# Nine half tiles of the adjacency matrix held in SBUF over five products, the ring of passing tiles cut from 14 buffers to 5

## The chip, the core and the metric

The kernel runs as one program on one core of a Trainium2 chip. The metric is the device time of one execution in microseconds (us), as the median of several runs. The core has the engines PE (TensorE, matmul), DVE (VectorE), ACT (ScalarE), POOL (GpSimd) and SP (SyncE, which here only issues transfers), and 16 DMA engines that move data between HBM and SBUF.

## The reference, cut to what matters

Four graph layers follow each other on 6250 nodes and 100000 edges. The change touches only the last two. The third layer is two graph convolutions, the fourth three rounds of averaging over neighbours, so the same sum over edges is formed five times:

```python
# third layer, run twice (33 -> 64 and 64 -> 32 features); src/dst have the self loops in them
h = x @ W
msg = h[src] * (dinv[src] * dinv[dst])[:, None]
out = jax.ops.segment_sum(msg, dst, num_segments=n) + b
...
# fourth layer
for _ in range(3):
    summed = jax.ops.segment_sum(x[src], dst, num_segments=N)
    x = summed / denom
    final = final + x * scale
```

The kernel forms each such sum as a product of node rows (32 or 33 features) with an adjacency matrix of 6272 x 6272 counts in 16-bit floats, which it builds in HBM in an early stage.

## The kernel before, in words

The first two layers, the sort of the edges and the building of the adjacency matrix take the first 11960 us; the change does not touch them. Then an object of the class `Adjacency` does the five products, each a call of `hop`.

The matrix is cut into 49 row blocks of 128 rows and into two column halves of 3136 columns (`HALF`). One block of one half is a *tile*: 128 partitions x 3136 values, 802,816 bytes. A product uses the 98 tiles in a fixed order, first the 49 of the left half, then the 49 of the right; below they are numbered 0 to 97 within a product. For each tile PE does seven matmuls of 448 columns (L1253) that add into seven PSUM banks. After tile 48 and after tile 97 seven matmuls add the extra row (L1266), and DVE and ACT empty the banks into `turned_sums`. PE turns the sums back in four groups, `fold_group` (L1237): the first two groups lie inside the right half, after tiles 61 and 73, the last two behind tile 97.

The tiles stream through a ring of `RING` = 14 buffers. SP issues every load (`fetch`, L1103), one DMA for a tile, all on one queue. Ahead of the first product, `begin` issues the first 14 loads, which need no wait. Inside a product, SP first issues the write of the node rows into an HBM table (L1152, `tab`, needed by one small gather), and then goes through the loads in order: for the load number n it waits until the semaphore `tile_used` shows that the tile that held the buffer, n - 14, was used by its last matmul, and issues it. These are tiles 14 to 97 of this product and then tiles 0 to 13 of the next one, except in the last product. PE waits for the semaphore of the buffer before a tile's first matmul. What opens a product on PE is `rows_split` (L1177): DVE splits the rows into three 16-bit parts, and PE starts when the first half of the rows is split.

Between products lies other work on the same rows: two linear layers between products 0 and 1, a layer normalisation between 1 and 2, only the mean between 2 and 3 and between 3 and 4. Between `begin` and product 0 lies the load of one value per node (`xn<-in_node_vec`, L2742 and L2744), on SP's same queue, for which the program waits before it scales the rows (L2757). Products are numbered 0 to 4 below.

Of the kernel before, what the change touches and what calls it, by code (L numbers as in the profile page):

```python
# [17 lines left out]
def gnn_stack_kernel(nc, t, out, stop=None):  # L18
# [30 lines left out]
    HALF = NP // 2  # L49
    HB = 7  # L50
    HW_B = HALF // HB
    RING = 14
    SPARE = -(-NP * PITCH // (1 << 17)) * (1 << 17)

    ctx = ExitStack()
# [38 lines left out]
    with ctx:  # L94
# [995 lines left out]
        class Adjacency:  # L1090


            def __init__(self, st):
                self.ring = [sb(st, f"tile{b}", [P, HALF], F16) for b in range(RING)]
                self.extra = sb(st, "extra", [P, NP], F16)
                self.tile_in = [counted(f"tile_in{b}") for b in range(RING)]
                self.tile_used, self.hop_no = sem("tile_used"), 0

            def fetch(self, sp, n):
                half, t_ = divmod(n % (2 * NT), NT)  # L1100
                if n >= RING:
                    sp.wait_ge(self.tile_used, n - RING + 1)
                sp.dma_start(self.ring[n % RING][:, :], adj_rows[:, t_, half * HALF:(half + 1) * HALF]).then_inc(self.tile_in[n % RING].sem, 16)  # L1103

            def begin(self):

# [20 lines left out]
            def hop(self, rows, tab, got, last):  # L1127

                w = rows.shape[2]
                hop_no, n0 = self.hop_no, self.hop_no * 2 * NT  # L1130
                self.hop_no += 1
                cut = NT // 2
                per = 512 // w
# [1 line left out]
                with ExitStack() as st, nc.Block() as block:  # L1135
# [14 lines left out]
                    @block.sync  # L1150
                    def _(sp):
                        sp.dma_start(nodes_of(tab), rows[:, :, :]).then_inc(c.sem, 16)  # L1152
                        for n in range(n0 + RING, n0 + 2 * NT + (0 if last else RING)):
                            self.fetch(sp, n)

                    @block.gpsimd
                    def _(g):
# [72 lines left out]
                    @block.tensor  # L1230
                    def _(pe):
                        nv, na = (HB + 1) // 2, HB // 2

                        def fold_group(n, psum):
                            lo, hi = groups[n]
                            for t_ in range(lo, hi):
                                last_one = pe.matmul(psum[:, (t_ - lo) * w:(t_ - lo + 1) * w], turned[:, t_ * P:(t_ + 1) * P],  # L1237
                                                     fold[0:3 * w, 0, :], start=True, stop=True)
                            last_one.then_inc(folded.sem, 1)

                        for half in range(2):
                            for t_ in range(NT):
                                n = n0 + half * NT + t_
                                if half == 0 and t_ in (0, cut):
                                    pe.wait_ge(split.sem, split.base + 1 + (t_ == cut))
                                pe.wait_ge(self.tile_in[n % RING].sem, 16 * (n // RING + 1))
                                for b in range(HB):
                                    if half == 1 and t_ == 0:
                                        if b % 2 == 0:
                                            pe.wait_ge(emptied_v.sem, emptied_v.base + b // 2 + 1)  # L1250
                                        else:
                                            pe.wait_ge(emptied_a.sem, emptied_a.base + b // 2 + 1)
                                    ins = pe.matmul(acc[0:3 * w, b, 0:HW_B], parts[:, t_, :, :].rearrange("p k f -> p (k f)"),  # L1253
                                                    self.ring[n % RING][:, b * HW_B:(b + 1) * HW_B], start=(t_ == 0), stop=False)
                                ins.then_inc(self.tile_used, 1)
                                if half == 1 and t_ == cut // 2:
                                    pe.wait_ge(split.sem, split.base + 3)
                                    fold_group(0, back)
                                if half == 1 and t_ == cut:
                                    pe.wait_ge(group_in.sem, group_in.base + 1)  # L1260
                                    fold_group(1, back)
                            if half == 0:
                                pe.wait_ge(split.sem, split.base + 4)
                            for b in range(HB):
                                lo = half * HALF + b * HW_B
                                pe.matmul(acc[0:3 * w, b, 0:HW_B], own_parts[:, :, :].rearrange("p k f -> p (k f)"),  # L1266
                                          self.extra[:, lo:lo + HW_B], start=False, stop=True).then_inc(full.sem, 1)
                        pe.wait_ge(emptied_v.sem, emptied_v.base + 2 * nv)
                        pe.wait_ge(emptied_a.sem, emptied_a.base + 2 * na)
                        pe.wait_ge(group_in.sem, group_in.base + 2)  # L1270
                        fold_group(2, back)
                        fold_group(3, acc[:, 0, :])
# [1625 lines left out]
```

## Time and profile before

| | |
|---|---|
| median of three runs | 13074.59 us (13068.18 to 13109.17) |
| profiled execution, its own time | 13095.35 us |
| span of its trace | 13093.6 us |
| busy: PE, DVE, ACT, POOL | 3414.1, 5561.3, 2474.4, 6757.8 us |
| first tile load issued | 11960.13 us from the start |
| product 0, first matmul | 12003.72 us |
| product 4, last tile's first matmul | 13055.14 us |

The page counts PE as busy where the trace has matmuls; times are from the start of the span. The share of an engine over the whole span says nothing here, since the change acts on the last 1130 us alone, so all that follows is read in that stretch. A DMA's time to landing runs from its issue on SP to the semaphore that says that all of it has arrived.

### The profile page before, as it was taken

Reading aid. Unit: us, or ns where it says so; the run is one execution under the profiler, and the core shown is the slowest. Engines: PE = TensorE matmul, PEld = TensorE weight load, DVE = VectorE, ACT = ScalarE, POOL = GpSimd, SP = SyncE. Lnnn points to the kernel's source line nnn. Section 1 sums busy time; section 2 is a strip of 40 time slices with the busy share of each in tenths; the row PEclk is TensorE's granted clock in tenths of the full one; section 3 lists DMA queues with packets and bytes.
Section 4 is the critical chain, followed back from the end, with each engine's and each line's share of the span. In section 5 each row is a group of like instructions: output and inputs, shape, how many; then the busy total and the mean of one; then the engine's idle time right before and its main releaser. Section 6 shows DMA issues by size and latency. Waiting matters only on the chain. (4 is left out here: it accounts for less than half of the span.)

```text
span 13093.6 us, 84697 instructions
## 1 busy us (share of the span) xinstructions
PE 3414.1 (26%) x19713; PEld 2106.6 (16%) x19713; DVE 5561.3 (42%) x6928; ACT 2474.4 (19%) x3593; POOL 6757.8 (52%) x6784
## 2 busy tenths in 40 slices
PE   2444301763333333302410000000100010005877
PEld 1222201331111111201410000000100010003544
DVE  7333385444444444202755432222322267774111
ACT  0222153332222222000200000111111134440000
POOL 0666575006666666374047765776677666651000
PEclk9555555885555555555755555555555555557899
DMA  6000022877777777100036642111111123335799
GB/s 266 3 2 3 12 93 70 334 297 228 241 235 234 235 235 237 26 0 0 0 102 188 179 123 27 35 32 32 31 33 34 29 61 95 95 97 168 316 384 363
DMA packets 587098, 1693.54 MB, mean 129 GB/s; under 512 B 267787, under 2 KB 322482, under 8 KB 568913
## 3 DMA queue, kind: packets, MB, share of 16 engines
q0 software_dynamic: 292720, 608.23, 18.3%
q1 hardware_dynamic: 230272, 722.30, 14.5%
q10 hardware_dynamic: 63952, 361.30, 7.4%
q8 instruction: 55, 0.90, 0.0%
q14 instruction: 99, 0.81, 0.0%
HBM read 1016.07 MB, written 675.24 MB: 129 GB/s over the span
## 5 line engine op out<-in xcount | busy, mean ns | idle before, releaser
L1987 POOL DMA_INDIRECT ring<-tab_gat,at x2352 | 2350.1, 999 | 934.5 <-issue 827.1
L710 POOL DMA_INDIRECT ring<-z_stn,at x1568 | 1517.1, 968 | 1489.7 <-POOLq L707 975.9
L710 POOL DMA_INDIRECT ring<-z_conv,at x784 | 791.8, 1010 | 885.6 <-POOLq L707 625.3
L564 POOL DMA_INDIRECT sorted<-rows,at x784 | 802.9, 1024 | 771.3 <-POOLq L562 536.1
L1507 PE MATMUL pair_acc<-pair_w,pair_cell 32*112 32x384 f32 (+1 forms) x1120 | 801.4, 885 | 1514.7 <-issue 634.3
L1086 POOL DMA_INDIRECT adj<-val_a,at_a x784 | 783.5, 999 | 338.9 <-issue 259.1
L2233 PE MATMUL acc<-spot,ones 128*128 128x128 f32 x6 | 2.3, 487 | 3532.6 <-PEq L1951 2323.3
L1253 PE MATMUL acc<-tile,parts 128*96 128x448 f16 (+1 forms) x3430 | 727.9, 361 | 254.6 <-DVE parts L1177 139.1
L1902 DVE COPY corner_banks<-w 128x56 f32 (+1 forms) x140 | 35.7, 255 | 1544.9 <-DMA ring<-z_stn,at 393.2
L2098 DVE COPY peak<-peak 128x6 f32<-128x6 f32 x112 | 21.7, 194 | 1566.5 <-DMA ring<-tab_gat,at 1520.2
L1507 PEld LDWEIGHTS pair_acc<-pair_w,pair_cell 32*112 32x112 f32 x1120 | 309.8, 295 | 2005.4 <-issue 2005.4
L2233 PEld LDWEIGHTS acc<-spot,ones 128*128 128x128 f32 x6 | 1.5, 311 | 3533.3 <-issue 3533.3
L882 PE MATMUL acc<-tail,hot 128*128 128x125 f32 (+2 forms) x294 | 67.8, 416 | 1885.8 <-PEq L880 1760.5
L1544 ACT COPY pair_block<-pair_acc 112x384 f32<-112x384 f32 (+1 forms) x896 | 380.8, 502 | 852.3 <-issue 414.6
L2134 DVE TENSOR_TENSOR_SCAN sums<-decay,sums 128x1176 f32<-128x1176 f32 (+1 forms) x112 | 517.4, 4619 | 29.0 <-issue 11.9
L1253 PEld LDWEIGHTS acc<-tile,parts 128*96 128x96 bf16 (+1 forms) x3430 | 402.6, 125 | 573.9 <-DMA tile<-adj 240.1
L2121 DVE TENSOR_TENSOR sums<-ring,weights_bank 128x1008 f32<-128x1008 f32 (+1 forms) x112 | 430.1, 3840 | 146.7 <-issue 114.3
L2022 ACT ACTIVATE weights_bank<-arg 128x168 f32<-128x168 f32 (+1 forms) x112 | 31.2, 279 | 2424.8 <-issue 1988.0
L1159 POOL DMA_INDIRECT own<-tab_gcn,ex_src x5 | 5.6, 1120 | 912.1 <-DMA tab_gcn<-hop 602.0
L2037 ACT COPY out_rows<-sums 128x1176 f32<-128x1176 f32 (+1 forms) x112 | 443.1, 3956 | 48.8 <-ACTq L2029 15.9
L1627 PE MATMUL planes<-wsb,turned 64*128 64x384 f32 (+1 forms) x1960 | 420.4, 535 | 74.5 <-PEq L1623 72.6
L1781 DVE TENSOR_TENSOR prod<-found,hot_hi 128x588 f32<-128x588 f32 x196 | 151.1, 771 | 619.3 <-remote 416.0
(468 smaller groups left out, 10003.3 us busy)
## 6 DMA issues: line engine op xcount, KB each, us to landing
tile<-adj SPq DMA_DIRECT2D x490, 784.0 KB, 21.4
z_stn<-block ACTq DMA_DIRECT2D x245, 800.0 KB, 4.8
z_conv<-pair_block ACTq DMA_DIRECT2D x224, 700.0 KB
run_gat<-out_rows SPq DMA_DIRECT2D x56, 1596.0 KB
adj<-zero SPq DMA_DIRECT2D x49, 1568.0 KB, 38.6
run_basis<-out_rows SPq DMA_DIRECT2D x28, 1750.0 KB
ring<-tab_gat,at POOLq DMA_INDIRECT x2352
run_gat<-out_rows SPq DMA_DIRECT2D x56, 672.0 KB
```

The source lines that it names most:

```text
L564: g.indirect_dma_start(out=dest, out_offset=bass.IndirectOffsetOnAxis(ap=at[b][:, k:k + 1], axis=0), in_=rows[b][:, k, :], in_offset=None) ...
L710: g.indirect_dma_start(out=view(bufs[b], k), out_offset=None, in_=table, in_offset=bass.IndirectOffsetOnAxis(ap=at[n][b][:, k:k + 1], axis ...
L1086: g.indirect_dma_start(out=adj, out_offset=bass.IndirectOffsetOnAxis(ap=at_a[:, k:k + 1], axis=0), in_=val_a[:, k:k + 1], in_offset=None). ...
L1253: ins = pe.matmul(acc[0:3 * w, b, 0:HW_B], parts[:, t_, :, :].rearrange("p k f -> p (k f)"), self.ring[n % RING][:, b * HW_B:(b + 1) * HW_ ...
L1507: last = pe.matmul(self.acc[g][0:self.nodes, n, 0:(hi - lo) * self.fo], self.cell[:, :], cols, start=True, stop=True)
L1544: last = a.copy(self.blocks[plane - slot][:, lo:hi, slot, :], self.acc[plane % 2][0:self.nodes, n, 0:(hi - lo) * self.fo].rearrange("p (u ...
L1627: ins = pe.matmul(self.acc[g][:, n, 0:(hi - lo) * self.fo], self.turned[rows, k, :], cols, start=True, stop=True)
L1781: v.tensor_tensor(prod[:, u * UN:(u + 1) * UN, :, :], found[n][:, :, 0:cols].rearrange("p j (d t) -> p j d t", d=D3), hot_hi[b][:, u * UN: ...
L1987: g.indirect_dma_start(out=ring[b][:, k, :], out_offset=None, in_=tab_gat, in_offset=bass.IndirectOffsetOnAxis(ap=at[b][:, k:k + 1], axis= ...
L2037: a.copy(out_rows[b][:, :, 0:n_sums], sums[b][:, :, :, :].rearrange("p h f j -> p j (h f)"))
L2121: v.tensor_tensor(sums[b][:, :, 1:per_head, :], val_of(ring[b]), ex.unsqueeze(2).to_broadcast([P, NH, width, ch]), ALU.mult)
L2134: v.tensor_tensor_scan(flat, decay[:, :, :, :].rearrange("p h f j -> p (h f j)"), flat, 0.0, ALU.mult, ALU.add).then_inc(dve_step, 1)
```

## The change

Nine tiles of the left half, numbers 0, 2, 4, ... 16, get buffers of their own (`held`). They are loaded once and stay there over all five products. The other 89 tiles of a product (`passing`) go through a ring of 5 buffers; 9 + 5 buffers take the space of the 14 before. `fetch` now counts passing tiles; on its first round it issues the load of a held tile just ahead of the passing tile that follows it, without a wait. Only a passing tile adds to `tile_used`, and PE waits for a held tile only in product 0. Over the five products SP issues 454 tile loads (9 + 5 x 89) where it issued 490 (5 x 98).

```diff
-    RING = 14
+    RING = 5
+    HELD = 9
...
-            def fetch(self, sp, n):
-                half, t_ = divmod(n % (2 * NT), NT)
-                if n >= RING:
-                    sp.wait_ge(self.tile_used, n - RING + 1)
-                sp.dma_start(self.ring[n % RING][:, :], adj_rows[:, t_, half * HALF:(half + 1) * HALF]).then_inc(self.tile_in[n % RING].sem, 16)
+                self.held = {2 * k: sb(st, f"held{k}", [P, HALF], F16) for k in range(HELD)}
+                self.held_in = {i: sem(f"held_in{i}") for i in self.held}
+                self.passing = [i for i in range(2 * NT) if i not in self.held]
+
+            def source(self, i):
+                half, t_ = divmod(i, NT)
+                return adj_rows[:, t_, half * HALF:(half + 1) * HALF]
+
+            def fetch(self, sp, f):
+                i = self.passing[f % len(self.passing)]
+                if f < len(self.passing) and i - 1 in self.held:
+                    sp.dma_start(self.held[i - 1][:, :], self.source(i - 1)).then_inc(self.held_in[i - 1], 16)
+                if f >= RING:
+                    sp.wait_ge(self.tile_used, f - RING + 1)
+                sp.dma_start(self.ring[f % RING][:, :], self.source(i)).then_inc(self.tile_in[f % RING].sem, 16)
...
-                        for n in range(n0 + RING, n0 + 2 * NT + (0 if last else RING)):
-                            self.fetch(sp, n)
+                        for f in range(f0 + RING, f0 + len(self.passing) + (0 if last else RING)):
+                            self.fetch(sp, f)
...
-                                n = n0 + half * NT + t_
+                                i = half * NT + t_
+                                if i in self.held:
+                                    tile = self.held[i]
+                                    if hop_no == 0:
+                                        pe.wait_ge(self.held_in[i], 16)
+                                else:
+                                    f = f0 + self.passing.index(i)
+                                    tile = self.ring[f % RING]
...
-                                pe.wait_ge(self.tile_in[n % RING].sem, 16 * (n // RING + 1))
+                                if i not in self.held:
+                                    pe.wait_ge(self.tile_in[f % RING].sem, 16 * (f // RING + 1))
...
-                                ins.then_inc(self.tile_used, 1)
+                                if i not in self.held:
+                                    ins.then_inc(self.tile_used, 1)
```

On SP, from the end of `begin` to the first loads of product 0, the kernel before has these rows (`tile_427` and `tile_428` are the last two of the 14 buffers, so tiles 12 and 13; `tile_415` is the first buffer again, tile 14):

```order
L1103 DMA tile_427<-adj 128x3136
L1103 DMA tile_428<-adj 128x3136
L1107 UNCONDITIONAL_BRANCH
L2735 UNCONDITIONAL_BRANCH [waits barrier_Pool_Activation_PE_DVE_SP_release]
L2742 DMA xn<-in_node_vec 128x48x1 [waits vec_zeroed]
L2744 DMA xn<-in_node_vec 106x1
L2732 UNCONDITIONAL_BRANCH [waits vec_load]
L1150 UNCONDITIONAL_BRANCH [waits barrier_Pool_Activation_PE_DVE_SP_release]
L1152 DMA tab_gcn<-xn 128x49x33
L1103 DMA tile_415<-adj 128x3136 [waits tile_used]
```

The same place on SP with the change (`held_425` is tile 8, `tile_419` tile 9, `held_426` tile 10, `tile_415` tile 11):

```order
L1110 DMA held_425<-adj 128x3136
L1113 DMA tile_419<-adj 128x3136
L1117 UNCONDITIONAL_BRANCH
L2754 UNCONDITIONAL_BRANCH [waits barrier_Pool_Activation_PE_DVE_SP_release]
L2761 DMA xn<-in_node_vec 128x48x1 [waits vec_zeroed]
L2763 DMA xn<-in_node_vec 106x1
L2751 UNCONDITIONAL_BRANCH [waits vec_load]
L1160 UNCONDITIONAL_BRANCH [waits barrier_Pool_Activation_PE_DVE_SP_release]
L1162 DMA tab_gcn<-xn 128x49x33
L1110 DMA held_426<-adj 128x3136
L1113 DMA tile_415<-adj 128x3136 [waits tile_used]
L1110 DMA held_427<-adj 128x3136
```

Ten tile loads, not 14, now stand ahead of the value per node, and the held tiles 10, 12, 14 and 16 stand behind the write of the table, among the loads of product 0.

On PE, the first tiles of product 1 before:

```order
L1253 MATMUL acc<-tile_415,parts 96x448 [waits tile_in0,rows_split]
L1253 MATMUL acc<-tile_415,parts 96x448 x6
L1253 MATMUL acc<-tile_416,parts 96x448 [waits tile_in1]
L1253 MATMUL acc<-tile_416,parts 96x448 x6
L1253 MATMUL acc<-tile_417,parts 96x448 [waits tile_in2]
L1253 MATMUL acc<-tile_417,parts 96x448 x6
```

And with the change, where ring buffers begin at the fifth since 89 is not a multiple of 5:

```order
L1271 MATMUL acc<-held_421,parts 96x448 [waits rows_split]
L1271 MATMUL acc<-held_421,parts 96x448 x6
L1271 MATMUL acc<-tile_419,parts 96x448 [waits tile_in4]
L1271 MATMUL acc<-tile_419,parts 96x448 x6
L1271 MATMUL acc<-held_422,parts 96x448 x7
L1271 MATMUL acc<-tile_415,parts 96x448 [waits tile_in0]
```

Up to tile 17 every second tile is a held one, and a ring buffer comes free once in two tiles.

## Rows read from the trace of the kernel before

**Rows 1.** DMA issues of the page: issuer, times, KB each, median us to landing

```profile
tile<-adj SPq DMA_DIRECT2D x490, 784.0 KB, 21.4
```

**Rows 2.** Timeline of PE in product 1: start us, duration us, instructions, [idle before]

```profile
12282.84 17.45 PE L1253 MATMUL acc<-tile,parts 128*96 128x448 f16 x78 [7.44 <-DVE parts L1177]
...
12331.17 1.52 PE L1253 MATMUL acc<-tile,parts 128*96 128x448 f16 x7 [0.41 <-DMA tile<-adj]
...
12452.82 1.52 PE L1253 MATMUL acc<-tile,parts 128*96 128x448 f16 x7 [0.42 <-DMA tile<-adj]
```

**Rows 3.** Windows: engines' busy us (count), then PE clock, DMA share, GB/s

```profile
12291.00:12296.00 5.00, 5.00 (x29) 3.23 (x27) 0.83 (x5) 0.00 (x0) 0.00 (x0) 1.00 0.97 361
...
12331.00:12456.00 125.00, 103.65 (x510) 57.53 (x510) 4.76 (x9) 2.63 (x6) 0.00 (x0) 1.00 1.02 417
```

**Rows 4.** Single tile loads at product 1's start, then 18 together: ns to issue, starts, landing

```profile
L1103 SPq DMA_DIRECT2D tile<-adj x1: 320/320/320, 12285.7 to 12285.7; - x1
DMA to landing us min/median/max: 4.3/4.3/4.3
...
L1103 SPq DMA_DIRECT2D tile<-adj x1: 319/319/319, 12289.5 to 12289.5; - x1
DMA to landing us min/median/max: 6.9/6.9/6.9
...
L1103 SPq DMA_DIRECT2D tile<-adj x18: 319/320/320, 12288.2 to 12310.7; - x18
DMA to landing us min/median/max: 4.4/11.4/16.5
```

**Rows 5.** First and last tile of products 2, 3 and 4 on PE's timeline

```profile
12494.94 35.38 PE L1253 MATMUL acc<-tile,parts 128*96 128x448 f16 x174 [28.80 <-DVE parts L1177]
...
12664.92 1.52 PE L1253 MATMUL acc<-tile,parts 128*96 128x448 f16 x7 [0.40 <-DMA tile<-adj]
...
12688.09 32.10 PE L1253 MATMUL acc<-tile,parts 128*96 128x448 f16 x153 [9.43 <-DVE parts L1177]
...
12860.02 1.52 PE L1253 MATMUL acc<-tile,parts 128*96 128x448 f16 x7 [0.42 <-DMA tile<-adj]
...
12880.59 34.67 PE L1253 MATMUL acc<-tile,parts 128*96 128x448 f16 x170 [9.43 <-DVE parts L1177]
...
13055.14 1.52 PE L1253 MATMUL acc<-tile,parts 128*96 128x448 f16 x7 [0.34 <-DMA tile<-adj]
```

**Rows 6.** Product 0 on PE's timeline: first tiles, first wait for a load, last tile

```profile
12003.72 25.12 PE L1253 MATMUL acc<-tile,parts 128*99 128x448 f16 x119 [83.99 <-DVE parts L1177]
12029.06 1.53 PE L1253 MATMUL acc<-tile,parts 128*99 128x448 f16 x7 [0.22 <-DMA tile<-adj]
...
12183.24 1.53 PE L1253 MATMUL acc<-tile,parts 128*99 128x448 f16 x7 [0.43 <-DMA tile<-adj]
```

**Rows 7.** Loads 9 and 10, then 13 and 14, of the 14 issued in `begin`

```profile
L1103 SPq DMA_DIRECT2D tile<-adj x2: 443/470/496, 11964.2 to 11964.7; - x2
DMA to landing us min/median/max: 15.7/16.4/17.1
...
L1103 SPq DMA_DIRECT2D tile<-adj x2: 1579/1892/2204, 11966.5 to 11968.8; - x2
DMA to landing us min/median/max: 21.4/21.5/21.6
```

**Rows 8.** Timeline between `begin` and product 0: the value per node

```profile
11981.44 0.39 SPq L2742 DMA_DIRECT2D xn<-in_node_vec  x1
...
11993.60 1.79 DVE L2757 COPY xn<-xcur 128x1568 f32<-128x1568 f32 x1 [12.73 <-PEq L2732]
```

**Rows 9.** Product 1, the first group turned back inside the right half

```profile
12384.86 3.66 PE L1237 MATMUL back<-fold,turned_sums 96*128 96x32 f32 x32
```

**Rows 10.** Windows ahead of product 2 and between products 3 and 4, columns as in rows 3

```profile
12487.00:12495.00 8.00, 0.06 (x1) 0.06 (x2) 6.25 (x11) 0.00 (x0) 0.00 (x0) 0.50 0.63 82
...
12863.00:12880.00 17.00, 7.11 (x50) 6.98 (x50) 8.79 (x11) 0.35 (x1) 0.00 (x0) 0.65 1.02 419
```

More of the change, by code:

```diff
@@ L1129, in hop @@
                 w = rows.shape[2]
-                hop_no, n0 = self.hop_no, self.hop_no * 2 * NT
+                hop_no, f0 = self.hop_no, self.hop_no * len(self.passing)
                 self.hop_no += 1
@@ L1253, in _ @@
                                     ins = pe.matmul(acc[0:3 * w, b, 0:HW_B], parts[:, t_, :, :].rearrange("p k f -> p (k f)"),
-                                                    self.ring[n % RING][:, b * HW_B:(b + 1) * HW_B], start=(t_ == 0), stop=False)
-                                ins.then_inc(self.tile_used, 1)
+                                                    tile[:, b * HW_B:(b + 1) * HW_B], start=(t_ == 0), stop=False)
+                                if i not in self.held:
+                                    ins.then_inc(self.tile_used, 1)
                                 if half == 1 and t_ == cut // 2:
```

## The prediction

> **What bounds the kernel now.** I read the DMA issues of the page first, then PE's timeline over the five products, then the windows of the same stretch, and last the tile loads one by one.
>
> The page lists 490 tile loads, with a median of 21.4 us from issue to landing [rows 1]. PE's timeline shows who waits for whom. In product 1 PE starts at 12282.84 and runs without a pause at first, since 14 tiles are there; at 12331.17 it waits for a load, and from then on it waits about 0.4 us ahead of each tile up to tile 97 at 12452.82 [rows 2]. The windows say what paces it: between 12331 and 12456 the DMA engines are busy all the time (share 1.02) at 417 GB/s, with PE granted 1.00 of its clock [rows 3]. At 417 GB/s a tile of 802,816 bytes takes 1.925 us, and 21.4 us to landing is a queue of 11 tiles. PE alone would need less: while it is not waiting, SP issues load after load as buffers come free, 18 loads from 12288.2 to 12310.7 [rows 4], which is 22.5 / 17 = 1.324 us for a tile. So a product ends when its last load lands, and its length is set by when the loads inside it begin and by how many there are.
>
> From its first matmul to that of tile 97, product 0 takes 12183.24 - 12003.72 = 179.5 us [rows 6], product 1 170.0 us [rows 2], products 2, 3 and 4 take 170.0, 171.9 and 174.6 us [rows 5].
>
> **The change, part by part.** *The number of loads that a product waits for does not fall.* Before, 14 of 98 tiles are there when products 1 to 4 begin and 84 are loaded while they run. Afterwards 9 held and 5 passing tiles are there, and 84 are loaded while they run. What is saved is 9 loads a product in the time between products, where PE waits for something else: it stops after tile 97 and starts anew when DVE has split the rows. I cost that at nothing; ahead of product 2 the DMA engines move only 82 GB/s [rows 10], so the 14 loads were done.
>
> *The loads begin later in products 1 to 4.* Times here are from PE's first matmul T0. In product 1 SP issues the load that waits for tile 0 at 12285.7 and the one for tile 1 at 12288.2 [rows 4], T0 + 5.4 (PE's clock is at its lower level at first, 0.50, as ahead of product 2 [rows 10]). From there a tile is released every 1.324 us. Before, each release starts a load, and 1.324 is less than 1.925, so the DMA queue grows from the start. Now only tiles 1, 3, ... 17 release a buffer, one in 2.65 us, which is more than 1.925: the queue runs dry. The nine loads that these releases start are those of tiles 11, 13, 15, 17, 18, 19, 20, 21 and 22, and the last is issued at 5.4 + 16 x 1.324 = 26.5 us. On an empty queue a load lands 4.3 us after its issue [rows 4], so tile 22 is there at 30.8, ahead of PE, which gets to it at 31.5. From tile 18 on every tile releases a buffer again; tile 23 lands at 32.7 and tile 24 at 34.7, with PE waiting, and from there it goes at 1.925 us. Tile 97 begins at 30.8 + 75 x 1.925 = 175.2 us. Against the four lengths above that is +5.2, +5.2, +3.3 and +0.6: **+14.3 us**. Products 3 and 4 lose less because in them the loads also began late before: the DMA engines still moved 419 GB/s of the 14 tiles up to product 4's start [rows 10].
>
> The Trainium skill (DMA: Bandwidth & Descriptors, section "Anatomy of one DMA") puts a DMA at about 2.0 us and its bytes at 436 GB/s, which makes 3.84 us of a tile, an estimate. By that tile 22 would land 0.5 us earlier in four products and the term would be 12.5 us; the row has 4.3, and I go by the row.
>
> *Product 0 gets four loads more.* Ahead of it only ten tiles are loaded. Tiles 10, 12, 14 and 16 are loaded while it runs, without a wait but behind the table write, in a stretch that is short of loads already: PE uses 17 tiles without a wait and then has to wait for tile 17 at 12029.06 [rows 6]. 88 loads in place of 84, 4 x 1.925 = **+7.7 us**. No starving here: tile 17 is the fourth load, and from releases alone it would land at about 2.9 + 4.3 + 3 x 1.925 = 13 us; it came at 25.3, because the table write held the queue for 12 us, and in that time the releases of tiles 1 to 7 queue up behind it.
>
> *The value per node comes earlier.* SP issues it at 11981.44, behind 14 loads, and the vector work that needs it begins at 11993.60 [rows 8]. The 14th load lands at 11968.8 + 21.6 = 11990.4, the tenth at 11964.7 + 17.1 = 11981.8 [rows 7]. With ten loads the queue is free as it is issued. The gain cannot be over 4 x 1.925 = 7.7 us, nor below nothing. I take **-4 us**, between the ends: its 6144 single values (in the order of SP above) need a few us by themselves, and no row has that time on an idle queue.
>
> *The smaller ring while the product runs.* With PE waiting, a buffer is taken for the load (4.3 us alone), its seven matmuls (1.324) and SP's next issue (0.32, 320 ns) [rows 4]. That is 5.9 us against 5 x 1.925 = 9.6: the DMA engines stay busy. The longest interruption of PE is the turning back after tile 61, 3.66 us [rows 9]. When it begins, the five next tiles are in flight, the last to land some 8.2 us later; PE then takes tile 62 and frees its buffer at about 3.66 + 1.32 + 0.3 = 5.3 us, and the load into it, alone 9.6 us, has its turn at 8.2 + 1.9 = 10.1. The cover is 0.5 us. I take nothing, and 1.9 us a product as the other end: in product 1 the third load, issued at 12289.5 with two ahead of it, landed at 12296.4, and the one before at 12288.2 + 4.4 = 12292.6 [rows 4], 3.8 us apart where 1.925 would do.
>
> *PE's and SP's instructions.* Fewer waits and issues, in the shade of loads: nothing.
>
> **Sum.** 14.3 + 7.7 - 4 = +18.0 us. The profiled execution took 13095.35 us (span 13093.6), which would become 13113.4; it lies 20.8 us over the median of 13074.59, so I add the sum to that: **13092.6 us**, +0.14%.
>
> **The rivals.** *A shallow queue is slow all along.* From 12291 to 12296, with two to four loads in flight, the DMA engines move 361 GB/s, not 417 [rows 3]. If that were due to the depth it would hold wherever only four can be in flight, so in all the ring's loads: 2.224 us for a tile, 0.299 more, for 4 x 75 + 88 = 388 loads, 116 us more: 13209 us. Against it: the third load of product 1 landed at 12296.4, the last of the 18 at 12310.7 + 16.5 = 12327.2, 16 loads later, which is 1.925 us each although the first of them had only three or four in flight [rows 4]. It decides if the pace stays above 1.95 us a tile late in a product. The Trainium skill speaks for this one (same page, section "Bandwidth": at least 1 MiB in a DMA for 75% of the peak, 341 GB/s at 1 MB). At 341 GB/s a tile would take 2.35 us, an estimate; the rows at 417 GB/s are of smaller DMAs with many queued, and no run here shows them with few.
>
> *Interruptions of PE drain the ring.* The 1.9 us above, once or up to three times a product (the change of halves and the two groups): +9.5 to +28 us, 13102 to 13121. For it is the thin cover, against it that PE takes up the backlog at 1.324 us a tile.
>
> *The saved transfers count after all, so faster.* 490 - 454 = 36 loads of 1.925 us are 69 us, which gives 13005 us. For it is that between products 3 and 4 the DMA engines do not rest [rows 10], so the chain of loads has no gap there. It decides if tile 97 comes earlier than T0 + 170 in products 1 to 4; for that the loads would have to begin at the pace of 1.925 from the first release, which half as many releases do not allow.
>
> *Nothing changes.* The later start is made up by something I don't see, as more of the gain ahead of product 0 and a quicker table write: 13075 us.
>
> **How the numbers follow.** My forecast 0.62, draining 0.12, nothing changes 0.12, a slow shallow queue 0.08, faster 0.06. 0.3%, about what a measurement of this kernel can tell from no change, is 39 us: faster means below 13035, slower above 13114. The forecast, no change and most of draining lie in between; I count a third of draining, the shallow queue and some scatter as slower (the three runs spread over 41 us), which gives 0.17 slower, 0.76 same, 0.07 faster. The forecast's own range goes from +14.3 us (the value per node gains all of 7.7) to +22 (it gains nothing): 13089 to 13097. With no change, draining and the scatter of runs the range is 13062 to 13135; it leaves out the two far rivals.
>
> **What would show it.** In the changed kernel's profile: 454 tile loads with a median to landing of 7 to 8 us, not 21.4; in products 1 to 4 nine loads about 2.65 us apart at the start; PE's waits beginning near tile 24, and tile 97 at T0 + 175, in product 0 at T0 + 187; still 417 GB/s late in each product; the step at L2757 of before some 4 us earlier. The prediction is wrong if the late windows show 360 GB/s (slower by over 0.5%), or if product 1 is as short as before, so that loads are not held up by releases.

## The result and the profile after

| | before | after |
|---|---|---|
| median of 22 runs each | 13081.87 us | 13107.54 us |
| lowest and highest | 13044.56 and 13116.34 | 13071.62 and 13140.16 |
| profiled execution, its own time | 13095.35 us | 13071.62 us |
| span of its trace | 13093.6 us | 13069.9 us |

The ratio of after to before is 1.002, with a 95% interval from 1.0011 to 1.0029, which is 14 to 38 us. The forecast was +18.0 us. The change costs a little and gains nothing.

The profiled execution of after happens to be its fastest of the 22, and the one of before lies above its median, so the two spans must not be subtracted. What can be compared is the stretch on which the change acts, from SP's first tile load to PE's first matmul of tile 97 in product 4. It is 13055.14 - 11960.13 = 1095.0 us before and 13030.85 - 11910.05 = 1120.8 us after: +25.8 us, as between the medians (+25.7). In one further execution of each kernel it is 1095.8 us before and 1119.9 us after.

The page's DMA issues of after, in the columns of [rows 1]. The first row is the loads into the ring, the second those of the held tiles:

```profile
tile<-adj SPq DMA_DIRECT2D x445, 784.0 KB, 8.0
...
held<-adj SPq DMA_DIRECT2D x9, 784.0 KB, 15.6
```

That is 454 loads, and in the median a load into the ring of 5 lands after 8.0 us, where it took 21.4 with the ring of 14.

The timeline of after answers to [rows 8], [rows 6], [rows 2], [rows 9] and [rows 5]. It has the load of the value per node and DVE's first use of it; product 0 with its first tile, a wait and its last tile; product 1 from its first tile to its last; and of products 2 to 4 the first tile, the first wait and the last tile:

```profile
11931.10 0.38 SPq L2761 DMA_DIRECT2D xn<-in_node_vec  x1
...
11936.91 1.79 DVE L2776 COPY xn<-xcur 128x1568 f32<-128x1568 f32 x1 [6.06 <-PEq L2751]
...
11947.12 2.82 PE L1271 MATMUL acc<-held,parts 128*99 128x448 f16 x7 [77.54 <-DVE parts L1187]
...
11968.64 2.85 PE L1271 MATMUL acc<-held,parts 128*99 128x448 f16 x7 [5.53 <-DMA held<-adj]
...
12137.91 1.53 PE L1271 MATMUL acc<-tile,parts 128*99 128x448 f16 x7 [0.39 <-DMA tile<-adj]
...
12231.68 2.85 PE L1271 MATMUL acc<-held,parts 128*96 128x448 f16 x7 [7.44 <-DVE parts L1187]
...
12265.83 1.53 PE L1271 MATMUL acc<-tile,parts 128*96 128x448 f16 x7 [1.55 <-DMA tile<-adj]
...
12340.03 3.66 PE L1247 MATMUL back<-fold,turned_sums 96*128 96x32 f32 x32
12343.52 8.13 PE L1271 MATMUL acc<-tile,parts 128*96 128x448 f16 x42
12353.00 1.53 PE L1271 MATMUL acc<-tile,parts 128*96 128x448 f16 x7 [1.34 <-DMA tile<-adj]
12356.46 1.52 PE L1271 MATMUL acc<-tile,parts 128*96 128x448 f16 x7 [1.93 <-DMA tile<-adj]
...
12410.14 1.52 PE L1271 MATMUL acc<-tile,parts 128*96 128x448 f16 x7 [0.39 <-DMA tile<-adj]
...
12451.69 2.85 PE L1271 MATMUL acc<-held,parts 128*96 128x448 f16 x7 [28.80 <-DVE parts L1187]
...
12486.35 1.52 PE L1271 MATMUL acc<-tile,parts 128*96 128x448 f16 x7 [1.15 <-DMA tile<-adj]
...
12632.55 1.53 PE L1271 MATMUL acc<-tile,parts 128*96 128x448 f16 x7 [0.42 <-DMA tile<-adj]
...
12655.21 2.85 PE L1271 MATMUL acc<-held,parts 128*96 128x448 f16 x7 [9.43 <-DVE parts L1187]
...
12689.10 1.52 PE L1271 MATMUL acc<-tile,parts 128*96 128x448 f16 x7 [1.43 <-DMA tile<-adj]
...
12832.22 1.52 PE L1271 MATMUL acc<-tile,parts 128*96 128x448 f16 x7 [0.39 <-DMA tile<-adj]
...
12853.34 2.85 PE L1271 MATMUL acc<-held,parts 128*96 128x448 f16 x7 [9.43 <-DVE parts L1187]
...
12886.77 1.52 PE L1271 MATMUL acc<-tile,parts 128*96 128x448 f16 x7 [1.05 <-DMA tile<-adj]
...
13030.85 1.53 PE L1271 MATMUL acc<-tile,parts 128*96 128x448 f16 x7 [0.31 <-DMA tile<-adj]
```

The lengths of the five products, first matmul to first matmul of tile 97, are 190.8, 178.5, 180.9, 177.0 and 177.5 us. Against 179.5, 170.0, 170.0, 171.9 and 174.6 that is +11.3, +8.5, +10.9, +5.1 and +2.9, together +38.7 us. What the products lose beyond the +25.8 is given back in two places: 6.5 us ahead of product 0, and 6.4 us between products, nearly all of it between products 0 and 1 (12231.68 - 12137.91 = 93.8 us where it was 12282.84 - 12183.24 = 99.6).

Ahead of product 0 it is the value per node: from its issue to DVE's first use it takes 5.8 us, where it took 12.2.

The ring's loads at the start of product 1 in after, in the form of [rows 4]: first the nine that tiles 1, 3, ... 17 release, then the one that tile 18 releases, then 33 of the steady part:

```profile
L1113 SPq DMA_DIRECT2D tile<-adj x9: 319/320/320, 12236.5 to 12257.7; - x9
DMA to landing us min/median/max: 4.2/4.5/5.9
...
L1113 SPq DMA_DIRECT2D tile<-adj x1: 319/319/319, 12259.0 to 12259.0; - x1
DMA to landing us min/median/max: 6.8/6.8/6.8
...
L1113 SPq DMA_DIRECT2D tile<-adj x33: 319/320/320, 12267.4 to 12328.7; - x33
DMA to landing us min/median/max: 7.0/8.0/8.0
```

The nine stand (12257.7 - 12236.5) / 8 = 2.65 us apart and land 4 to 6 us after their issue, so two are in flight, seldom three, and the DMA engines move 282 GB/s there (first window below). The last of them landed 4.2 us after its issue, at 12261.9. The next one, for tile 23, was issued only 1.3 us after it, yet landed at 12259.0 + 6.8 = 12265.8, 3.9 us later. PE waits for exactly that tile, at 12265.83 in the timeline above.

Windows of after, columns as in [rows 3]: in product 1 at its start, behind the turning back and in the steady part, and between products 0 and 1, of which the last section tells:

```profile
12236.00:12258.00 22.00, 22.00 (x118) 14.32 (x117) 3.30 (x14) 0.00 (x0) 0.74 (x1) 1.00 0.86 282
...
12344.00:12352.00 8.00, 7.66 (x41) 4.63 (x39) 0.41 (x1) 0.00 (x0) 0.00 (x0) 1.00 0.97 350
12277.00:12332.00 55.00, 44.89 (x209) 23.39 (x210) 2.21 (x4) 1.39 (x3) 0.00 (x0) 1.00 1.02 418
12154.00:12169.00 15.00, 12.23 (x68) 10.51 (x68) 3.44 (x4) 3.60 (x4) 0.00 (x0) 0.61 0.00 1
```

The steady part goes at 418 GB/s, as before with 14 buffers. Behind the turning back, where PE goes through six tiles without a wait, it is 350.

### The profile page after: what moved, and what is told of

It is laid out like the page before. It is cut to its first block and busy times, and to the rows that moved or that the text cites. A ratio compares the mean times of both kernels' runs of the same rounds, so it can differ in the third digit from the quotient of the medians.

```text
span 13069.9 us, 84657 instructions
## 1 busy us (share of the span) xinstructions
PE 3405.5 (26%) x19713; PEld 2096.0 (16%) x19713; DVE 5559.4 (43%) x6928; ACT 2473.7 (19%) x3593; POOL 6752.7 (52%) x6784
## 5 line engine op out<-in xcount | busy, mean ns | idle before, releaser
L1271 PE MATMUL acc<-tile,parts 128*96 128x448 f16 (+1 forms) x3115 | 674.1, 360 | 139.1 <-DMA tile<-adj 139.0
L2153 DVE TENSOR_TENSOR_SCAN sums<-decay,sums 128x1176 f32<-128x1176 f32 (+1 forms) x112 | 517.3, 4619 | 29.0 <-issue 12.2
L1271 PEld LDWEIGHTS acc<-tile,parts 128*96 128x96 bf16 (+1 forms) x3115 | 359.5, 124 | 443.1 <-DMA tile<-adj 272.8
```

The source lines that it names most:

```text
L2153: v.tensor_tensor_scan(flat, decay[:, :, :, :].rearrange("p h f j -> p (h f j)"), flat, 0.0, ALU.mult, ALU.add).then_inc(dve_step, 1)
```

## The experiments

The theory, called *start* below: the products are longer because the loads inside them begin later, and the pace after that is the same. The first rival, *depth*: five buffers make every load slower. The second, *drain*: each interruption of PE empties the ring. A single run of a kernel scatters by some tens of us here (one and the same kernel before gave 13089.83, 13120.81 and 13189.76 us), so single runs are compared by the lengths of their products, and the one kernel that was to be better was run twelve times. Two unchanged runs show how well the lengths repeat: within 1.5 us in each product before, within 4 us after.

**All 14 buffers loaded ahead of product 0.** The held tiles are no longer loaded in the first round of the ring:

```diff
-                if f < len(self.passing) and i - 1 in self.held:
-                    sp.dma_start(self.held[i - 1][:, :], self.source(i - 1)).then_inc(self.held_in[i - 1], 16)
...
-                        for n in range(RING):
-                            self.fetch(sp, n)
+                        for i in sorted(list(self.held) + self.passing[:RING]):
+                            if i in self.held:
+                                sp.dma_start(self.held[i][:, :], self.source(i)).then_inc(self.held_in[i], 16)
+                            else:
+                                self.fetch(sp, self.passing.index(i))
```

> The change, with one part undone: all nine held tiles and the five ring tiles are loaded ahead of product 0 (14 loads, as in the kernel before), where the change loads ten there and four inside product 0. My theory prices that part at four loads of 1.925 us inside product 0, less what the value per node gains by standing behind ten loads and not 14. So tile 97 of product 0 should begin about 180 us after the product's first matmul (the kernel before 179.5, the change 190.7), and the step that waits for the value per node should come about 6 us later again after its issue (12.2 us, the change 5.8). The rival, that product 0 is longer because its loads come in a shallow ring, leaves product 0 at about 190. Products 1 to 4 stay as with the change, tile 97 at about 178, by every theory.

Product 0 took 182.2 us, not 190.8, products 1 to 4 took 179.5, 180.1, 180.6 and 179.4, as in after. The value per node needed 12.0 us again. So the four loads that the change moved into product 0 cost 6 to 9 us there (after took 190.8 and, run again, 188.3), and they explain nothing of products 1 to 4.

**The same held tiles in other places.** With all 14 loaded ahead, the nine held tiles are first the first nine, then every tenth:

```diff
-    HELD = 9
+    HELD_AT = list(range(9))
```

In the second kernel the new line is `HELD_AT = [10 * k for k in range(1, 10)]`.

> As the run before (14 loads ahead of product 0), but the held tiles are tiles 0 to 8 and not every second one of the first 17. By the start theory the first release comes with tile 9 at 5.4 + 8 x 1.324 = 16.0 us, its load lands at 20.3, and 83 more at 1.925 us bring tile 97 to 180 us in products 1 to 4, plus about 2 us for the slow third load and 1 to 3 us for the ring that drains at the turning back: 183 to 185 us, against 178 with the change. The rival, a shallow queue that is slow all along, depends on the five buffers alone and leaves tile 97 at about 178.

> As the two runs before (14 loads ahead of product 0, ring of 5), but the held tiles are 10, 20, 30 and so on to 90. By the start theory every one of the first tiles releases a buffer, so the loads begin at 2.9 us and land from 7.2 us on: tile 97 at 7.2 + 83 x 1.925 = 167, plus about 2 us for the slow third load and 1 to 3 us for the drain at the turning back: 169 to 172 us in products 1 to 4 (the kernel before 170.0, 170.0, 171.9, 174.6; the change about 178). The rival, a shallow queue that is slow all along, leaves it at about 178.

This is the test of *start*: buffers, loads and bytes are the same in all three, only the moments of the releases differ. PE's timeline in product 1 with the first nine held, first tile, first wait and last tile:

```profile
12268.57 13.93 PE L1272 MATMUL acc<-held,parts 128*96 128x448 f16 x63 [7.44 <-DVE parts L1188]
...
12291.61 1.52 PE L1272 MATMUL acc<-tile,parts 128*96 128x448 f16 x7 [1.16 <-DMA tile<-adj]
...
12452.67 1.53 PE L1272 MATMUL acc<-tile,parts 128*96 128x448 f16 x7 [0.41 <-DMA tile<-adj]
```

With every tenth tile held: the first tiles, the first wait, a wait behind the turning back and the last tile:

```profile
12288.62 12.19 PE L1272 MATMUL acc<-tile,parts 128*96 128x448 f16 x49 [7.44 <-DVE parts L1188]
12301.60 1.53 PE L1272 MATMUL acc<-tile,parts 128*96 128x448 f16 x7 [0.80 <-DMA tile<-adj]
...
12411.52 1.52 PE L1272 MATMUL acc<-tile,parts 128*96 128x448 f16 x7 [1.38 <-DMA tile<-adj]
...
12462.45 1.52 PE L1272 MATMUL acc<-tile,parts 128*96 128x448 f16 x7 [0.41 <-DMA tile<-adj]
```

Nothing is released while PE goes through the first nine, and product 1 takes 184.1 us (products 2 to 4: 184.3, 183.5, 184.2). Spread out, it takes 173.8 (172.1, 175.9, 173.1), 5 us less than after. *Start* is shown. But 172 to 176 lies above what *start* alone makes (167 us) and in part above the 169 to 172 that were expected, and PE's waits say why: several of 0.8 to 2.1 us in each product, one of them always 13 to 15 us after the turning back begins, at tile 68. That one is *drain*; others stand at the start, and the rest at single places between.

The rest are not random. The page lists two DMA queues for instructions, q8 and q14, on the same 16 engines as the loads. From the first kernel above, with every second tile held and all 14 loaded ahead, here is PE's wait at tile 38 of product 1, and the row of a packet of q8 among the DMA queues from 12335 to 12336 us: one packet, 0.02 MB, 6.8% of what 16 engines can take in 1 us, which is one engine for 1.1 us.

```profile
12338.98 1.52 PE L1272 MATMUL acc<-tile,parts 128*96 128x448 f16 x7 [1.93 <-DMA tile<-adj]
...
q8 instruction: 1, 0.02, 6.8%
```

Counted behind tile 24 of each product, the five traces with a ring of 5 have 61 waits of PE for a load that are longer than 0.6 us: 20 stand at tiles 68 and 69, and each of the other 41 ends 2 to 4.3 us after a packet of an instruction queue has started. Of 119 such packets there, 42 are followed by such a wait. No run takes the packets away, so that they are the cause is not shown.

**Depth.** The change with 4 and 10, and with 3 and 11 in place of 5 and 9:

```diff
-    RING = 5
-    HELD = 9
+    RING = 4
+    HELD = 10
```

In the second kernel the numbers are 3 and 11.

> The change with a ring of 4 and ten held tiles (0, 2, ... 18), the same space. If the ring only has to cover the time that a buffer is taken, 5.9 us against 4 x 1.925 = 7.7, the DMA engines still move 417 GB/s late in a product; the start costs 0.8 us more a product than with the change, and the drain at the turning back grows to 3 to 5 us: tile 97 at 180 to 183 us. If a queue of three or four loads is slow by itself, as the 361 GB/s at the start of product 1 of the kernel before could mean, the pace is 2.2 us a tile all along, some 370 GB/s late in a product, and tile 97 begins at about 200 us.

> The change with a ring of 3 and eleven held tiles (0, 2, ... 20), the same space. A ring of 4 moved 399 to 404 GB/s late in a product where a ring of 5 moves 417 to 419. If what counts is the time that a buffer is taken (5.9 us and what the scatter of single loads adds), three buffers give at best 5.9 / 3 = 1.97 us a tile, with the 0.3 to 0.4 us that a ring of 4 shows beyond its bound rather 2.1 to 2.2: 365 to 385 GB/s and tile 97 at 195 to 205 us. If a load is slow whenever only two or three are in flight (330 to 360 GB/s, as at the start of product 1), the windows show 340 GB/s or less and tile 97 begins beyond 215 us.

One window of product 1 in the steady part (55 us, from 45 us after its first matmul) with four buffers:

```profile
12348.00:12403.00 55.00, 42.54 (x199) 22.03 (x198) 2.21 (x4) 1.39 (x3) 0.00 (x0) 1.00 1.01 404
```

With three:

```profile
12437.00:12492.00 55.00, 36.00 (x150) 18.73 (x151) 0.03 (x1) 0.00 (x0) 0.00 (x0) 0.91 0.90 306
```

Four buffers keep 399 to 404 GB/s in products 1 to 4, which take 184.5 to 186.7 us; the pace is about 2.0 us a tile, between the two expectations. Three keep 306 to 321, and the products take 222 to 228 us. There the sum of a buffer's times failed (it gave 195 to 205), and the rival that few loads in flight move fewer bytes was right: the sum took a lone load's 4.3 us, while with three buffers a load takes 6.0 us in the median, and 6.0 + 1.3 + 0.3 us for three buffers are 2.5 us a tile, 316 GB/s. PE's lower clock in this window (0.91) is not the reason, since products 2 and 3 have 315 and 321 GB/s at 0.97. So *depth* is real, but begins below five.

**A ring of 7.** Seven buffers for the ring, with seven held tiles, every twelfth; all 14 loaded ahead of product 0:

```diff
-    RING = 5
-    HELD = 9
+    RING = 7
+    HELD_AT = [12 * k for k in range(1, 8)]
```

And, to tell the two apart, the kernel before with `RING = 7` in place of 14 and nothing held.

> A ring of 7 and seven held tiles spread over the product (12, 24, ... 84), the same space as the change, 14 loads ahead of product 0. Against the run with a ring of 5 and nine spread tiles (tile 97 at 172 to 176 us in products 1 to 4) only the depth changes; 84 loads lie inside a product in both. If the 3 to 7 us over the bound of 169 there are single waits and drains that two more buffers cover, tile 97 begins at 169 to 170 us and the waits of over 0.6 us late in a product are gone. The rival, that they come from the held tiles' places or from the DMA engines, leaves them, with 172 to 176.

> The other part of the change alone: the kernel before with a smaller ring (7 buffers, half of the space) and no held tile. By my theory only two things count, how many loads lie inside a product and when the first of them begins: 91 loads from the release of tile 0 on, the first landing at 7.2 us, so tile 97 at 7.2 + 90 x 1.925 + 2 = 182 us in products 1 to 4 (before 170 to 175). Held tiles are then worth 1.925 us a product each, and the ring's depth beyond what keeps the queue full nothing. Between products 0 and 1, where PE's clock was at its lower level throughout behind a ring of 14 and at the higher one for some microseconds behind the smaller rings, the time from tile 97 to product 1 should be 92 to 95 us if the 14 loads behind the product are the cause, and 99.6 as before if it is chance.

With seven held and spread, product 1 in PE's timeline (first and last tile):

```profile
12342.77 17.82 PE L1272 MATMUL acc<-tile,parts 128*96 128x448 f16 x84 [7.44 <-DVE parts L1188]
...
12511.74 1.52 PE L1272 MATMUL acc<-tile,parts 128*96 128x448 f16 x7 [0.37 <-DMA tile<-adj]
```

It takes 169.0 us (169.7, 169.5, 169.4 in products 2 to 4), with no wait over 1.1 us and none over 0.6 us at tiles 67 to 69: two more buffers cover the interruptions that five don't. A ring of 7 with nothing held takes 183.0 to 183.4 us (182 expected), although its steady pace is the same 418 GB/s. In its five products it has six waits of more than 0.6 us behind tile 24, the longest 1.94 us at tile 69 of product 1, and all six stand right behind a packet of an instruction queue. The difference of 13.4 to 14.0 us is seven loads less inside the product, 7 x 1.925 = 13.5: this is what a buffer more is worth if it does not delay the loads. Between products 0 and 1 the ring of 7 with nothing held took 97.5 us, neither the 92 to 95 nor the 99.6 of the expectation.

**Ten loads ahead of product 0, nothing else.** The kernel before with its ring of 14, with four of the first 14 loads moved into product 0:

```diff
-                        for n in range(RING):
+                        for n in range(10):
...
-                        for n in range(n0 + RING, n0 + 2 * NT + (0 if last else RING)):
+                        for n in range(n0 + (RING if hop_no else 10), n0 + 2 * NT + (0 if last else RING)):
```

> The kernel before with one part of the change alone: ten of the 14 first loads are issued ahead of product 0 and four inside it. The step that waits for the value per node should come 6 us earlier after its issue (5.8 us as with the change, 12.2 before), and tile 97 of product 0 four loads later, at about 187 us after the first matmul (before 179.5); together about +1.5 us. Products 1 to 4 as before: 170, 170, 172, 175. If the longer product 0 of the change (190.7) were due to the ring of 5 alone, product 0 stays at 180 here.

Its timeline has the value per node, and of product 0 the first tile, the first wait and the last tile:

```profile
12036.40 0.38 SPq L2742 DMA_DIRECT2D xn<-in_node_vec  x1
...
12042.34 1.79 DVE L2757 COPY xn<-xcur 128x1568 f32<-128x1568 f32 x1 [6.20 <-PEq L2732]
...
12052.47 15.43 PE L1253 MATMUL acc<-tile,parts 128*99 128x448 f16 x70 [77.59 <-DVE parts L1177]
12072.24 7.96 PE L1253 MATMUL acc<-tile,parts 128*99 128x448 f16 x28 [4.35 <-DMA tile<-adj]
...
12241.98 1.53 PE L1253 MATMUL acc<-tile,parts 128*99 128x448 f16 x7 [0.42 <-DMA tile<-adj]
```

The value per node takes 5.9 us, and product 0 takes 189.5 us (187 expected), as in after, with 14 buffers: what happens ahead of and in product 0 goes with the moved loads alone, not with the smaller ring. Products 1 to 4 (170.4, 170.4, 173.7, 173.5) are those of before.

**A version that should beat both.** A ring of 7 with ten held tiles, 17 buffers (SBUF has the room in this stretch), every ninth tile held; ten loads ahead of the value per node, the other seven behind it:

```diff
-    RING = 5
-    HELD = 9
+    RING = 7
+    HELD_AT = [9 * k for k in range(1, 11)]
...
+                        for f in range(RING):
+                            self.fetch(sp, f)
+                        self.hold(sp, 0, 10 - RING)
...
+                        adjacency.hold(sp, 10 - RING, len(HELD_AT))
                         sp.wait_ge(c.sem, c.base)
```

> A version meant to be faster than both: a ring of 7 and ten held tiles (three buffers more space than before) spread over the product (9, 18, ... 90), ten loads ahead of the value per node and the other seven held tiles behind it, ahead of the table write. Product 0 begins 6 us earlier, and in products 1 to 4 only 81 loads lie inside: tile 97 at 7.2 + 80 x 1.925 + 2 = 163 to 165 us against 170.0, 170.0, 171.9 and 174.6: 5, 5, 7 and 10 us. Product 0: 81 loads behind a table write that comes some 5 us later, tile 97 at 176 to 180. Together some 30 to 36 us faster than before, a ratio of 0.9973 to 0.9978. If the time between products or the turning back hides the gain, the ratio is 0.999 to 1.000.

PE's timeline, first and last tile of product 1:

```profile
12351.25 14.01 PE L1274 MATMUL acc<-tile,parts 128*96 128x448 f16 x63 [7.44 <-DVE parts L1190]
...
12515.19 1.52 PE L1274 MATMUL acc<-tile,parts 128*96 128x448 f16 x7 [0.39 <-DMA tile<-adj]
```

The products take 178.3, 163.9, 163.8, 164.0 and 164.3 us; the stretch from the first load to the last tile takes 1050.9 us, 44 less than before and 69 to 70 less than in the two traces of after. The products give 32 of the 44, about as expected; 7.4 us come from the time between products 0 and 1 (92.2 us, where before had 99.6), which no part of the expectation foresaw. The median of 12 runs is 13129.72 us beside 13168.42 (17 runs of the kernel before on the same chip, which is slower throughout than the one above). The medians differ by 38.7 us; on record are a ratio of 0.9962 and an interval of 0.9944 to 0.9979. So it is faster than the kernel before; beside the changed kernel it was compared by the stretch alone.

**Both kernels once more**, without an edit:

> The kernel before once more, for how far its products repeat: tile 97 at 179.5, 170.0, 170.0, 171.9 and 174.6 us within 2 us, if the lengths that the comparison rests on are the kernel's and not this one execution's. From tile 97 of product 0 to product 1 it should take 99.6 us again if that is the kernel's own.

> The changed kernel once more: tile 97 at 190.8, 178.5, 180.9, 177.0 and 177.5 us, within some 3 us because the single waits behind a shallow ring fall by chance. From tile 97 of product 0 to product 1 it should take about 93.8 us again if the smaller ring is the cause of the shorter time there.

Before: 181.0, 170.7, 169.4, 171.6 and 174.9 us. After: 188.3, 178.5, 176.9, 179.8 and 180.0. The sums differ by 35.9 us, in the first pair by 38.7. Product 2 of after is 4 us shorter than in its first trace, a little more than the 3 us expected. From tile 97 of product 0 to product 1 it is 97.8 us before, not 99.6, and 94.4 after.

## Why the prediction was right, step by step

The measured +25.7 us has the sign and the mechanisms of the forecast, but lies above the forecast's own span of +14.3 to +22 us; only the wider range of 13062 to 13135 us, made for no change, draining and scatter as well, holds it. Within the sum, one term was far too small and a gain was missing; that the two partly cancel is luck.

*What bounds the kernel*: right. The end of a product is set by when its loads begin and by how many there are; the same number of buffers and loads gave 174, 179 and 184 us by the place of the held tiles alone. The nine loads stood 2.65 us apart as forecast, the last landed at 30.2 us after the first matmul (forecast 30.8).

*The loads begin later in products 1 to 4*: the mechanism was right, the term too small, 14.3 us where 27.4 were measured (8.5 + 10.9 + 5.1 + 2.9). Two pieces were missing. The forecast let the pace of 1.925 us begin with the load behind tile 22, so tile 23 at T0 + 32.7; in after PE got it at 34.1, 34.7, 33.9 and 33.4 us, together 5.3 us late: when the nearly empty queue fills at this place, the second load, issued 1.3 us after the first, lands 3.9 us after it. (This is not so of every queue that fills: in `begin`, where loads are issued 0.4 to 0.5 us apart, the second lands 1.9 us after the first in the kernel before, 2.1 us in after. Why it is 3.9 here stays open.) [Rows 4] had this interval at the start of product 1 (3.8 us), and the prediction used it only as the other end of a different term. From tile 23 to 97 the pace of 1.925 us makes 74 x 1.925 = 142.5 us; measured were 144.3, 146.2, 143.1 and 144.1, together 7.7 us more. That is what was costed at nothing under *the smaller ring while the product runs*. The first load of after landed 4.3 us after its issue, as in the row, and the nine 4.2 at the least; the 3.84 us estimated from the Trainium skill (DMA: Bandwidth & Descriptors, section "Anatomy of one DMA") are not borne out here, and that section is about DMAs issued from GpSimd, where SP issues these.

*Interruptions of PE drain the ring*: this rival was partly right, beside the forecast and not in place of it. In product 1 two waits behind the turning back are 1.34 and 1.93 us where 0.4 is usual; the second follows an instruction packet as well. The cover of 0.5 us that the prediction worked out was too thin: it let the loads land 1.925 us apart, and the window there has 350 GB/s, which is 2.29 us a tile. A wait of more than 0.6 us at tile 68 or 69 stands in 23 of the 25 products that have a ring of 5; with rings of 7 and 14 it stands in 2 of 30, both right behind an instruction packet. The 7.7 us over four products are 1.9 us a product, the rival's price for one interruption in each, but that match is chance: they lie unevenly (1.8, 3.7, 0.6, 1.6), and of them the waits behind instruction packets, the second one of product 1 among them, make 3.8 us above the usual 0.4, the other waits at tiles 68 and 69 make 2.8. The prediction named no waits of the second kind.

*Product 0 gets four loads more*: right, forecast +7.7, measured +7.3 to +11.3 over two pairs of runs, and +8.5 to +10.0 in the kernel that does this alone. In after PE waits 5.53 us at 11968.64 for held tile 10, the first of the four, which stands behind the table write. That the cost can be more than four loads goes with this write: it landed after 24.9 us where it took 21.2. In the second pair it took 22.6 and 23.0 us, and less the write's time to landing product 0 is 7.6 and 7.7 us longer with the change, which is four loads.

*The value per node comes earlier*: forecast -4 with bounds of 0 and -7.7, measured -6.4 (12.2 to 5.8 us); the kernel with all 14 ahead has 12.0 again.

*A shallow queue is slow all along*: false at five buffers, where the steady pace is 418 GB/s; it is partly true at four and true at three. In the window of 361 GB/s that the prediction read for this rival, three to five loads were in flight, not two to four: the loads issued from 12288.2 on, 1.3 us apart, of which the third of the product landed at 12296.4. The Trainium skill's rule (DMA: Bandwidth & Descriptors, section "Bandwidth", at least 1 MiB in a DMA for 75% of the peak, measured there on DMAs issued from GpSimd) spoke for this rival; the trace does not agree with it at five, since transfers of 784 KB, issued from SP, reach 418 GB/s there.

*The saved transfers count after all*: false. With 14 buffers 84 tiles are loaded inside a product whether the other 14 are held or lie ready in the ring, and the best place for the held ones, spread with a ring of 7, gave 169.0 and 169.7 us in products 1 and 2, where before had 170.0. Only in products 3 and 4 is something of this rival there: 169.5 and 169.4 us where before had 171.9 and 174.6, since the loads ahead of them had no time to finish [rows 10]. The version with 17 buffers gains by three loads less, 3 x 1.925 = 5.8 us of the 6.1 us in product 1, and not by holding as such.

*Not foreseen*: 6.4 us less between products (4.6 in the second pair), mostly in the one gap of which the last section tells; no run shows that the change causes it. It made up for half of what the term of the later loads lacked, and so, by luck, the sum came near: +18.0 forecast, +25.7 between the medians; in the traces +38.7 in the products, -6.5 ahead of them, -6.4 between them.

## What to carry to other kernels

Where a stream of loads paces a loop, it is the number of buffers filled before the loop starts that saves loads inside it, whether their tiles are held or lie in a ring; holding helps where the pause between loops is too short to fill the ring, and it costs where the held parts lie at the front, even as every second one, since the releases that start the stream then come late. A ring must also cover its reader's interruptions at the slower pace that loads have when the queue fills again: here three and four buffers were too few for the pace, five kept the pace and not the interruptions, seven kept both. A shallow ring also passes single late loads on to its reader. Loads that may come later should stand behind a small one that the next step waits for.

## What the hardware showed that I had not expected

Between products 0 and 1 the two linear layers ran at two speeds. Windows of before from there, 17 us behind the first matmul of tile 97:

```profile
12200.00:12215.00 15.00, 13.02 (x58) 10.93 (x58) 2.80 (x3) 2.82 (x4) 0.00 (x0) 0.50 0.52 213
```

PE's granted clock is at its lower level there (0.50, 1.2 GHz); in after the last of the four windows above has 0.61, so PE was at the higher level for a part of it. This goes with the length of the gap in all 13 traces. In five of them the clock is 0.50 from here up to the next product, and the gap is 97.5 to 99.6 us (before in both executions, the ring of 14 with ten loads ahead, the ring of 7 with nothing held, every tenth tile held). In the other eight a part is at the higher level, and it is 92.2 to 95.1 us. What decides the level stays open: it is not the loads still in flight alone, since the kernel with every tenth tile held and the ring of 7 with nothing held had none in the same window (2 GB/s) and 0.50 nevertheless.

A table write of 6272 short rows took 21.2 to 25.9 us to land ahead of product 0, whose rows are 132 bytes, and 6 to 8 us ahead of the later products, whose rows are 128 bytes, except that with the ring of 14 it took 12.3 to 15.2 us ahead of products 3 and 4, where loads issued earlier had not landed yet. Ahead of product 0 none were left but in the version with 17 buffers (25.9 us): in the kernel before, the last of the 14 loads had landed 9 us before the write was issued, and it still took 21.2 us. So what stood ahead in the queue does not make the difference; that the row's size does is likely, but no run changes it alone.
